# Mixture-of-experts slots: 25 full slots and nine mixed ones of four 32-row units in place of 39 full slots

## The diff under test

The list of rows is laid out in 25 full slots of 128 rows and 36 units of 32 rows. An expert's rows first fill full slots while there are any; the rest goes to units, each with an expert of its own. Four units make a mixed slot, nine in all, so a layer runs 34 slots. The mixed slots stand at 2, 6, 10, 14, 17, 21, 25, 29 and 33 in the order of work. In a mixed slot each product is made of four column tiles: a stationary operand of 32 columns, whose result goes to 32 partitions of the bank, with the weights of its own expert as the moving operand. Unit 0 reads its weights by TensorE's register index; the weights of units 1 to 3 are copied into a buffer (own1, own3 by VectorE, own2 by ScalarE, three 128x512 copies each, with a register load of the expert's number ahead of each), once per mixed slot. The routing gets the operations that the two kinds of places need.

```diff
-ST = TOP * NT + E - 1
+FULL = 25
+Q = 32
+QPS = P // Q
+UNITS = ((TOP * NT - FULL) * P + E * (Q - 1)) // Q
+MIXED = -(-UNITS // QPS)
+ST = FULL + MIXED
+MIXED_AT = [(j * ST + 25) // MIXED for j in range(MIXED)]
+FULL_AT = [i for i in range(ST) if i not in MIXED_AT]
+SLOT = [FULL_AT.index(i) if i in FULL_AT else FULL + MIXED_AT.index(i) for i in range(ST)]
 PARTS = 3
...
             over = take(E * NT).rearrange("p (e t) -> p e t", e=E)
-            tiles, tiles_upto, first_slot, ones8 = (take(E) for _ in range(4))
+            tiles, tiles_upto, ones8, full_upto, full_before, full, left_over = (take(E) for _ in range(7))
+            units, units_upto, shift, split_at = (take(E) for _ in range(4))
+            NX = FULL + MIXED * QPS
             before = take(P)
             ones = take(P)
-            passed = take(ST * E).rearrange("p (s e) -> p s e", e=E)
-            expert_f = take(ST)
-            expert_of = take(ST).bitcast(U32)
+            late = take(NT * E).rearrange("p (t e) -> p t e", e=E)
+            passed = take(NX * E).rearrange("p (s e) -> p s e", e=E)
+            expert_f = take(NX)
+            expert_of = take(NX).bitcast(U32)
             spot = take(TOP * NT).rearrange("p (k t) -> p k t", k=TOP)
...
             x_stored = sem(name + "_x_stored")
+            own1 = xn[:].rearrange("p t d -> p (t d)")[:, 0:3 * F].rearrange("p (q f) -> p q f", q=3)
+            own3 = xT[:, 0:3 * F].rearrange("p (q f) -> p q f", q=3)
+            own2 = take(3 * F).rearrange("p (q f d) -> p q f d", q=3, f=NF)
+            own13_ready, own2_ready = sem(name + "_own13_ready"), sem(name + "_own2_ready")
             gate32 = take(P // NC)
...
                     link(nc.vector.scalar_tensor_tensor(
-                        out=over, in0=count[:, 0:NT].rearrange("p (a t) -> p a t", a=1).to_broadcast([P, E, NT]), scalar=float(P),
-                        in1=upto[:, :, NT - 1:NT].to_broadcast([P, E, NT]), op0=ALU.mult, op1=ALU.is_lt))
+                        out=over, in0=count[:, 1:1 + NT].rearrange("p (a t) -> p a t", a=1).to_broadcast([P, E, NT]), scalar=float(P),
+                        in1=upto[:, :, NT - 1:NT].to_broadcast([P, E, NT]), op0=ALU.mult, op1=ALU.is_le))
+                    nc.vector.tensor_tensor(place, upto.rearrange("p e t -> p t e"), tot.rearrange("p e t -> p t e"), ALU.subtract)
                     link(nc.vector.tensor_reduce(out=tiles, in_=over, axis=AX.X, op=ALU.add))
+                    nc.vector.tensor_tensor(place, place, ps[:, 3, 0:NT * E].rearrange("p (t e) -> p t e", e=E), ALU.add)
                     link(nc.vector.tensor_tensor_scan(tiles_upto, ones8, tiles, 0.0, ALU.mult, ALU.add))
-                    link(nc.vector.tensor_tensor(first_slot, tiles_upto, tiles, ALU.subtract))
-
-                    link(nc.vector.tensor_tensor(place, upto.rearrange("p e t -> p t e"), tot.rearrange("p e t -> p t e"), ALU.subtract))
-                    link(nc.vector.scalar_tensor_tensor(out=place, in0=per_expert(first_slot), scalar=float(P), in1=place,
+                    nc.vector.tensor_scalar(full_upto, tiles_upto, float(FULL), None, ALU.min)
+                    link(nc.vector.tensor_tensor(full_before, tiles_upto, tiles, ALU.subtract))
+                    link(nc.vector.tensor_scalar(full_before, full_before, float(FULL), None, ALU.min))
+                    link(nc.vector.tensor_tensor(full, full_upto, full_before, ALU.subtract))
+                    link(nc.vector.scalar_tensor_tensor(out=left_over, in0=full, scalar=-float(P), in1=upto[:, :, NT - 1],
                                                         op0=ALU.mult, op1=ALU.add))
-                    link(nc.vector.tensor_tensor(place, place, ps[:, 3, 0:NT * E].rearrange("p (t e) -> p t e", e=E), ALU.add))
+                    link(nc.vector.tensor_scalar(units, left_over, 1.0 / Q, (Q - 1.0) / (2 * Q), ALU.mult, ALU.add))
+                    link(nc.vector.tensor_scalar(units, units, float(3 * 2 ** 22), None, ALU.add))
+                    link(nc.vector.tensor_scalar(units, units, -float(3 * 2 ** 22), None, ALU.add))
+                    link(nc.vector.tensor_tensor_scan(units_upto, ones8, units, 0.0, ALU.mult, ALU.add))
+                    nc.vector.scalar_tensor_tensor(out=place, in0=per_expert(full_before), scalar=float(P), in1=place,
+                                                   op0=ALU.mult, op1=ALU.add)
+                    link(nc.vector.tensor_tensor(shift, units_upto, units, ALU.subtract))
+                    nc.vector.tensor_scalar(split_at, full_upto, float(P), None, ALU.mult)
+                    link(nc.vector.tensor_scalar(shift, shift, float(Q), float(FULL * P), ALU.mult, ALU.add))
+                    nc.vector.tensor_tensor(late, place, per_expert(split_at), ALU.is_ge)
+                    link(nc.vector.tensor_tensor(shift, shift, split_at, ALU.subtract))
+                    link(nc.vector.tensor_tensor(late, late, per_expert(shift), ALU.mult))
+                    link(nc.vector.tensor_tensor(place, place, late, ALU.add))
                     link(nc.vector.tensor_tensor(t0, oh1, place, ALU.mult))
...
-                    link(nc.vector.tensor_tensor(passed, count[:, 0:ST].rearrange("p (s a) -> p s a", a=1).to_broadcast([P, ST, E]),
-                                                 tiles_upto.rearrange("p (a e) -> p a e", a=1).to_broadcast([P, ST, E]), ALU.is_ge))
+                    nc.vector.tensor_tensor(passed[:, 0:FULL], count[:, 0:FULL].rearrange("p (s a) -> p s a", a=1).to_broadcast([P, FULL, E]),
+                                            full_upto.rearrange("p (a e) -> p a e", a=1).to_broadcast([P, FULL, E]), ALU.is_ge)
+                    link(nc.vector.tensor_tensor(passed[:, FULL:NX], count[:, 0:NX - FULL].rearrange("p (s a) -> p s a", a=1).to_broadcast([P, NX - FULL, E]),
+                                                 units_upto.rearrange("p (a e) -> p a e", a=1).to_broadcast([P, NX - FULL, E]), ALU.is_ge))
                     link(nc.vector.tensor_reduce(out=expert_f, in_=passed, axis=AX.X, op=ALU.add))
...
+                    def copy_own13(m, part):
+
+                        if part == 0 and m == 0:
+                            dve.wait_ge(expert_known, 1)
+                        if part == 0 and m >= 1:
+                            dve.wait_ge(up_ready, MIXED_AT[m - 1] + 1)
+                        own, weight = ((own1, w1), (own3, w3))[part]
+                        for j in range(1, QPS):
+                            n = FULL + m * QPS + j
+                            e = nc.vector.value_load(expert_of[0:1, n:n + 1], min_val=0, max_val=E - 1)
+                            ins = nc.vector.tensor_copy(own[:, j - 1, :], weight[:, e, :])
+                        ins.then_inc(own13_ready, 1)
+
                     take_turned(0)
+                    copy_own13(0, 0)
+                    copy_own13(0, 1)
                     for i in range(ST + 2):
...
                             nc.vector.tensor_copy(y[:, s % YB, :], ps[:, 7, 0:D]).then_inc(y_ready, 1)
+                        for m in range(1, MIXED):
+                            for part in (0, 1):
+                                if i == MIXED_AT[m - 1] + part:
+                                    copy_own13(m, part)
...
-                    def gather(s):
+                    def gather(i):
+                        s = SLOT[i]
                         nc.gpsimd.indirect_dma_start(
-                            out=xs[:, s, :], out_offset=None, in_=token_rows,
-                            in_offset=bass.IndirectOffsetOnAxis(ap=gather_row[:, s:s + 1], axis=0)).then_inc(gathered[s % AHEAD], 16)
+                            out=xs[:, i, :], out_offset=None, in_=token_rows,
+                            in_offset=bass.IndirectOffsetOnAxis(ap=gather_row[:, s:s + 1], axis=0)).then_inc(gathered[i % AHEAD], 16)
...
                         nc.gpsimd.indirect_dma_start(
-                            out=result_rows, out_offset=bass.IndirectOffsetOnAxis(ap=result_row[:, s:s + 1], axis=0),
+                            out=result_rows, out_offset=bass.IndirectOffsetOnAxis(ap=result_row[:, SLOT[s]:SLOT[s] + 1], axis=0),
                             in_=y[:, s % YB, :], in_offset=None).then_inc(y_stored[s % YB], 16)
...
                     norm.scalar(act)
+
+                    def copy_own2(m):
+
+                        if m == 0:
+                            act.wait_ge(moe_loaded, 48)
+                            act.wait_ge(expert_known, 1)
+                        else:
+                            act.wait_ge(down_ready, MIXED_AT[m - 1] + 1)
+                        for j in range(1, QPS):
+                            n = FULL + m * QPS + j
+                            e = nc.scalar.value_load(expert_of[0:1, n:n + 1], min_val=0, max_val=E - 1)
+                            ins = nc.scalar.copy(own2[:, j - 1, :, :], w2[:, e, :, :])
+                        ins.then_inc(own2_ready, 1)
+
+                    copy_own2(0)
```

(38 more changed lines are left out.)

## The computation

```python
def _L1_ffn_ref(hidden_states, gate_w, w1, w2, w3):
    E = 8
    ...
    x = hidden_states.reshape(-1, H)
    logits = x @ gate_w
    mult, sel = _sparse_mixer_routing(logits)      # sel: the two best experts of each token, mult: their factors
    w = jnp.sum(mult[:, :, None] * (sel[:, :, None] == jnp.arange(E)[None, None, :]), axis=1)
    h = jax.nn.silu(jnp.einsum('th,ehf->etf', x, w1)) * jnp.einsum('th,ehf->etf', x, w3)
    out = jnp.einsum('etf,efh,te->th', h, w2, w)
    return out.reshape(B, S, H)
x = x + _L1_ffn_ref(_layernorm(x, axis=-1), L1_ffn_gate_w, L1_ffn_w1, L1_ffn_w2, L1_ffn_w3)
```

## Baseline

| what | value |
| --- | --- |
| time, median of 3 runs | 1174.83 us (1173.61 to 1175.95) |
| the profiled execution, its span | 1177.9 us |
| TensorE busy over the span | 1009.3 us (86%) |
| VectorE busy over the span | 808.1 us (69%) |
| TensorE busy in 753.9 to 884.0 us (slots of the first experts layer) | 125.52 us, granted clock 1.00 |
| TensorE busy in 1040 to 1155 us (slots of the second) | 115.00 us of 115.00, granted clock 1.00 |
| VectorE, ScalarE and GpSimd busy in 1040 to 1155 us | 42.48, 38.77 and 67.67 us |
| span and TensorE busy, 1000 to 1028 us (norm and routing of the second layer) | 28.00 and 20.68 us, granted clock 0.87 |

### Its profile

The page is one execution under the profiler, slowest core; times in us unless marked ns, Lnnn a source line. Parts: engine busy times, 40 slices in busy tenths (PEclk is TensorE's granted clock), DMA queues, the critical chain, the costliest instruction groups (busy, mean ns, idle before and its releaser), DMA issues. The chain is left out here.

```text
span 1177.9 us, 18330 instructions
## 1 busy us (share of the span) xinstructions
PE 1009.3 (86%) x6327; PEld 523.2 (44%) x6327; DVE 808.1 (69%) x1504; ACT 510.3 (43%) x1048; POOL 432.2 (37%) x506
## 2 busy tenths in 40 slices
PE   5587899999999999879868976899994996799993
PEld 3232322322222332456645424566662664566662
DVE  6886989999889780288987976533337786733335
ACT  5344577588777677532113102133334431133333
POOL 3320110011011111137862871266652785156661
PEclk9598999999999899979979997999996997899997
DMA  6753500000000000242100201011112210111114
GB/s 127 173 97 55 108 2 2 1 2 2 1 1 2 2 2 2 95 125 70 52 1 10 80 18 36 14 43 42 44 36 81 63 36 1 36 39 41 43 41 122
DMA packets 50207, 51.50 MB, mean 44 GB/s; under 512 B 7668, under 2 KB 39804, under 8 KB 50108
## 3 DMA queue, kind: packets, MB, share of 16 engines
q1 hardware_dynamic: 45128, 40.11, 13.7%
q0 software_dynamic: 4992, 10.23, 3.2%
HBM read 33.22 MB, written 16.91 MB: 43 GB/s over the span
## 5 line engine op out<-in xcount | busy, mean ns | idle before, releaser
L731 DVE TENSOR_REDUCE mpart<-ps 128x2 f32<-128x1024 f32 (+3 forms) x320 | 324.7, 1061 | 48.0 <-PE ps L782 30.6
L859 ACT ACTIVATE arena<-ps 128x512 f32<-128x512 f32 (+3 forms) x640 | 291.7, 542 | 133.1 <-PE ps L799 132.6
L799 PE MATMUL ps<-arena 51*128 51x512 bf16 (+3 forms) x640 | 175.6, 357 | 13.2 <-DMA arena<-mrow 5.8
L813 PE MATMUL ps<-arena,w 128*32 128x512 f32 (+3 forms) x1280 | 154.2, 554 | 2.7 <-ACT arena L859 2.2
L782 PE MATMUL ps<-arena 51*128 51x512 bf16 (+3 forms) x640 | 141.7, 361 | 13.2 <-DVE mpart L731 5.8
L701 POOL TENSOR_SCALAR_AFFINE_SELECT arena<-arena 128x512 f32<-128x512 f32 x64 | 40.8, 637 | 300.1 <-ACT arena L859 230.1
L1697 ACT ACTIVATE arena<-ps 128x512 f32<-128x512 f32 x78 | 46.6, 598 | 214.7 <-PE ps L1763 200.2
L1104 POOL TENSOR_TENSOR arena<-arena 128x512 f32<-128x512 f32 x96 | 121.1, 1274 | 42.4 <-DVE arena L1156 42.1
L799 PEld LDWEIGHTS ps<-arena 51*128 51x128 bf16 x640 | 49.3, 94 | 167.5 <-ACT arena L859 131.1
L1156 DVE TENSOR_TENSOR_SCAN arena<-ps,arena 128x512 f32<-128x512 f32 x96 | 118.3, 1253 | 0.4 <-POOL arena L1109 0.4
L1607 DVE COPY arena<-ps 128x128 f32<-128x128 f32 x78 | 22.8, 292 | 135.8 <-PE ps L1753 96.9
(11 more groups left out here) (267 smaller groups left out, 1479.4 us busy)
## 6 DMA issues: line engine op xcount, KB each, us to landing
w<-in_w SPq DMA_DIRECT2D x2, 2048.0 KB, 10.9
arena<-results SPq DMA_DIRECT2D x16, 256.0 KB, 5.0
arena<-q_stack SPq DMA_DIRECT2D x8, 384.0 KB
arena<-k_stack SPq DMA_DIRECT2D x8, 384.0 KB
arena<-g_v SPq DMA_DIRECT2D x9, 256.0 KB, 3.9
arena<-r_v SPq DMA_DIRECT2D x9, 256.0 KB, 3.6
arena<-l_v SPq DMA_DIRECT2D x9, 256.0 KB, 3.6
tokens<-arena SPq DMA_DIRECT2D x8, 256.0 KB, 2.4
```

Source lines behind the costliest of these rows:

```text
L731: nc.vector.tensor_reduce(out=mpart[:, 2 * pl:2 * pl + 2, t, kc], in_=ps[:, bank:bank + 2, 0:width], axis=AX.X, op=ALU.max).then_inc(ring_ ...
L799: nc.tensor.matmul(ps[:, n % ST, off:CH], rows(Ks, j % 2, 2 * g + j // 2, kt * P, (kt + 1) * P), rows(Qs, j % 2, 2 * g + j // 2, c * CH + ...
L813: ins = nc.tensor.matmul(ps[32 * j:32 * j + 32, O, off:CH], vg[kt // (NT // 2)][:, kt % (NT // 2), g * GH + j, :], probs[:, u % 2, j, off: ...
L859: nc.scalar.activation(probs[:, n % 2, j[0], off:CH], ps[:, (GH * n + j[0]) % ST, off:CH], ACT.Exp, scale=float(HD) ** -0.5).then_inc(exp_ ...
```

## A guess before measuring

The prediction took TensorE to bound the slot loop and summed -31.5 (fewer slots) + 5.5 (mixed slots) + 11 (routing and first copies) + 3 (copies in the loop) = -12 us, giving 1163 us, range 1152 to 1175.

## Timing with the edit

New time over old: 0.9964, so close to no change.

The time fell from 1174.39 us (median of 6 runs) to 1170.14 us (1167.99 to 1172.44, 6 runs): ratio 0.9964, 95% interval 0.995 to 0.9977, so it is 4.25 us faster. That lies in the predicted range of 1152 to 1175 us, but is only a third of the 12 us that were forecast.

The account below looks back on a forecast made before the run.

Parts of the forecast that it names:

- the term for the column tiles: Mixed slots on TensorE: tiles cost little more than full matmuls; a guessed 0.3 us per slot, 18 x 0.3 = 5.5 us.
- a second term, for the wait ahead of the loop: Before the second turned slot: six VectorE weight copies take 4 us and delay that slot by about 2.5 us.
- Five slots fewer in two layers remove 31.5 us.: Slot loop, bound by TensorE at 3.15 us per slot: 5 x 3.15 x 2 = 31.5 us off the path.
- The routing grows by 3 us per layer.: Ahead of the loop: about nine more links of 0.2 us each and several wider operations, about 3 us per layer.
- Copies inside the loop cost 3 us in all.: Inside the loop: three copies, about 2 us, mostly hide in an idle gap of 1.97 us; 3 us allowed in all.
- The strongest way to a slower kernel: Mixed slots: tiles don't overlap or copies hold up both following slots, 1.8 us each; +12 us, 1187 us; slower 0.11.

## Afterwards

### Why the prediction was right on the direction and wrong on the size

The change is faster, as forecast, but by 4.25 us and not by 12. **Cause.** Ten slots fewer are worth 31.6 us, and by the two traces about 26 us of that are spent again. The largest part, some 11 us, goes to TensorE itself: in each of the 18 mixed slots it passes from full matmuls to column tiles and back twice, and those four switches cost 0.6 to 0.7 us. With the mixed slots computed by full matmuls, and all else left, the kernel took 1160.63 us (ratio 0.9873 to the kernel before, against 0.9964 for the change), 10.7 us less. The step of the prediction that failed is the term for the column tiles, 5.5 us for the 18 mixed slots, where 10.7 were measured; a second term, for the wait ahead of the loop, was too small by 2 us.

- *Five slots fewer in two layers remove 31.5 us.* Right as far as the traces show: the slot lasted 3.16 us with TensorE busy all the time, and it is still TensorE that carries the chain.
- *Column tiles cost TensorE about what full matmuls do, and 0.3 us per mixed slot, a guess, covers all else: 5.5 us (18 x 0.3 is 5.4).* The first half is right inside a tiled group, the second is the step that failed most. Inside, the passes (each float32 matmul runs as two) follow at the pace of full ones, 0.11 us apart in the down product and 0.43 in the up product. The forecast took this pace from groups of different length in attention, and such a slope leaves out what stands at a group's ends. The edges are dearer: 0.09 us more on entering each tiled product, 0.22 on leaving the down product and 0.11 on leaving the up product, with smaller ones behind; together 0.70 us, 18 x 0.70 = 12.6 us by the trace and 10.7 by the times. That it is the switch and not the number of small instructions was shown by halving these while adding one pair of switches in the down product: the kernel got 4.8 us slower (1174.06 us). At a switch the weight load begins together with its matmul, while between groups of one kind it begins 0.11 us ahead; the trace shows where the time stands, not what TensorE does in it. The Trainium skill, TensorEngine Tiling (Array Packing), section Key Properties, says "Mode switching requires drain", and that this holds for a change of the tiling mode, not of the tile. By that rule the extra time should stand at the edges alone, and the trace agrees: 0.11 us between passes within a group, 0.33 from the last tiled pass to the next full one.
- *The copies for the first mixed slot delay the second slot by 2.5 us per layer: 5 us.* The delay was right, 2.35 us in the first of the two layers and 2.63 in the second (5.12 and 5.19 us between the first two turned slots, 2.77 and 2.56 before), though partly by luck: a copy was priced at up to 0.68 us and lasted 0.43, but with a register load ahead of each the copies started 0.75 us apart. What the term left out is what the wait does to TensorE: in the second layer, after 3.10 us idle, the granted clock was 0.50 for the next slot, and the third turned slot came 5.31 us after the second instead of 2.99, another 2.3 us. In the first of the two layers, after 2.82 us idle, the clock stayed at 1.00. With the first mixed slot one place later and its copies inside the loop the clock stayed at 1.00 in both and the kernel took 1163.42 us (ratio 0.9903), 7.2 us less than the change. The Trainium skill, TensorE: Matmul & The Clock Gate, section The HAM clock gate, has the clock pass at half or full rate by how busy TensorE has lately been. The second layer's trace agrees, with 0.50 behind the wait and 1.00 where there was none.
- *The routing grows by 3 us per layer.* Right: 2.71 and 3.05 us by the traces.
- *Copies inside the loop cost 3 us in all.* About right: without them the kernel took 1166.89 us, 2.7 us less, though the two intervals overlap (0.9919 to 0.9963 and 0.995 to 0.9977), so the times alone leave it open. In the trace they delay one slot of four and cost 0.15 us per mixed slot, 18 x 0.15 = 2.7 us.
- *The strongest way to a slower kernel, tiles that don't overlap at 1.8 us per mixed slot,* did not come about: the first passes of the four tiles start within 0.02 us of one another, and the copies hold up one slot by 0.3 us, not both.

The trace of the kernel before already held edges between full and tiled groups. In attention a tiled group of 128 columns, which begins at 488.80 us, stands between two groups of full instructions (timeline of TensorE):

```profile
488.56 0.31 PE L821 MATMUL ps<-cstb,identb 128*128 128x320 bf16 x1
...
489.16 0.72 PE L821 MATMUL ps<-cstb,identb 128*128 128x320 bf16 x4
```

The full instructions of L821 start 0.14 us apart, as four take 0.72 us and one 0.31, but the tiled group starts 0.24 after one; and the next full one starts 0.36 after the tiled group, whose two passes at 0.11 take 0.22. That is 0.24 us for one tiled group. With two of them in a mixed slot 18 x 0.48 = 8.6 us, an estimate from these rows alone, as the neighbours here are of another type (bf16). The starts of the neighbours would have given most of a price that the length of the group did not.

The account closes to within 1 us: 31.6 gained, less 10.7 for the switches, 2.7 for the copies in the loop, 7.2 for the start and 5.8 for the routing, leaves 5.2 us; 4.25 were measured. Each experiment took one part out of the changed kernel, so the sum supposes that the parts don't act on one another, and each difference is uncertain by some 2 to 4 us. The routing's part is read from the two traces alone and was not tried on its own. Against the forecast, the switches and the start were 5 and 2 us dearer, and these two terms make the miss.

### What to carry to other kernels

Where TensorE is busy without a gap, price a change of its tiling by the number of switches between full and tiled groups, not by the rate inside a long tiled run: here four switches cost 0.6 to 0.7 us, a fifth of a 3.16 us slot. Longer tiled groups should spread that thinner, which no run here tried. Most of that price stood in the trace of the kernel before, from start to start between a tiled group and its full neighbours. Look also for preparations that stand between the first iterations of a pipelined loop: here they left TensorE idle for about 3 us, which in one of the two layers cost another 2.3 us in clock, and moving them into the loop saved 7.2 us.

### What the runs showed of the hardware

- A 128x512 float32 copy from SBUF to SBUF took VectorE 0.43 us, where the gating product of the same size with one operand in PSUM took 0.68. With a register load of the expert's number ahead of each, copies start 0.75 us apart, with some 0.32 us between them in which VectorE is idle. The same copy took ScalarE 0.62 us.
- The clock's fall after a wait of about 3 us is not certain. In four kernels with the copies ahead of the loop (the change, the one with full matmuls in the mixed slots, the one without copies in the loop and the one with more switches) TensorE was idle for 2.8 us in the sixth layer and for 2.7 to 3.1 in the eighth. In the eighth layer the clock fell in all four, and the third turned slot came 5.31 us after the second in three and 4.40 in one; in the sixth it fell in two, where the slot came after about 4.1 us, and stayed at 1.00 in two, where it came after 2.99. In the kernel before, without such a wait, it stayed at 1.00 and the slot came after 2.99 to 3.00 us in both layers. So what the wait cost in clock differs from one execution to another, and the 2.3 us hold for the profiled one.
